# Gate and up halves of a tile's fourth hidden part in two PSUM banks, with the gate half signalled alone

### What does this kernel compute?

```python
x = x + xattn(layernorm(x), ctx, ctx)      # 8192 tokens of 256, 16 heads
x = x + ffn(layernorm(x))                  # 8 experts, 2 picked for each token
# ffn, for expert e:  h1 = x W1 + low-rank + b1;  h3 = x W3 + low-rank + b3
#                     g = silu(h1) * h3       (512 wide)
#                     y = g W2 + low-rank + b2
# out = sum over the two picked experts of gate * y
```

### What does the change do?

- TensorE: the up half of part 3 goes to another bank (`up_bank`, which is `bank[2]`, not used by the later tiles before); for later tiles the last matmul of part 3's gate half signals a new semaphore, `last_gate_ready`. In head tiles part 3 keeps its bank and its one signal.
- ScalarE: silu 3 of a later tile waits for `last_gate_ready` instead of `h_ready`. In all tiles silu 3 (and in head tiles `chain(3)`) stands ahead of high 2.
- VectorE: product 3 of a later tile waits for silu 3 and for `h_ready`, and reads `up_bank`. In all tiles product 3 (and `chain(3)`) stands ahead of low 2.

```diff
+    LAST = MC - 1
+    last_gate_ready = sem("f_last_gate_ready")
...
             for kind in range(2):
+                if b < 2:
+                    out = h_bank[b][:, kind, :]
+                elif m == LAST and kind:
+                    out = up_bank[:, 0:FT]
+                else:
+                    out = h_bank[b][:, kind * FT:kind * FT + FT]
                 for c in range(KC):
...
+                if m == LAST and kind == 0 and not from_head(T):
+                    ins.then_inc(last_gate_ready, 1)
             ins.then_inc(h_ready, 1)
...
         def gated(T, e, m):
-            act.wait_ge(h_ready, T * MC + m + 1)
+            if m == LAST and not from_head(T):
+                act.wait_ge(last_gate_ready, T + 1)
+            else:
+                act.wait_ge(h_ready, T * MC + m + 1)
...
             act_high(T, 1)
-            act_high(T, 2)
             gated(T, e, 3)
             chain(3)
+            act_high(T, 2)
             act_high(T, 3)
...
+        act.sem_inc(last_gate_ready, HEAD)
...
         def bank_of(T, m):                      # VectorE: the up half
+            if m == LAST:
+                return up_bank[:, 0:FT]
...
             dve.wait_ge(silu_ready, T * MC + m + 1)
+            if m == LAST and not from_head(T):
+                dve.wait_ge(h_ready, T * MC + MC)
...
             act_low(T, 1)
-            act_low(T, 2)
             product(T, e, 3)
             between(3)
+            act_low(T, 2)
             act_low(T, 3)
```

More of the change, by code:

```diff
@@ L276, in program @@
             act=[ct_hi[k][:].rearrange("p c t -> p (c t)").rearrange("p (m t) -> p m t", t=FT) for k in range(2)],
-            head_xt=head_xt, h_bank=[s_bank[0], s_bank[1], bank[0], bank[1]],
+            head_xt=head_xt, h_bank=[s_bank[0], s_bank[1], bank[0], bank[1]], up_bank=bank[2],
             y_bank=[pv_bank, st_bank[1]], low_bank=st_bank[0], last_use=last_use, bank_free=bank_free,
@@ L1374, in experts @@
     act_hi, act_lo = at["act"]
-    h_bank, y_bank = at["h_bank"], at["y_bank"]
+    h_bank, y_bank, up_bank = at["h_bank"], at["y_bank"], at["up_bank"]
     low_bank = at["low_bank"][:].rearrange("p c t -> p (c t)")
@@ L1570, in hidden @@
             for kind in range(2):
+                if b < 2:
[4 more added lines that the diff above has]
+                    out = h_bank[b][:, kind * FT:kind * FT + FT]
                 for c in range(KC):
                     col = (2 * kind + c) * 512 + m * P
-                    ins = halves_matmul(pe, h_bank[b][:].rearrange("p n t -> p (n t)")[:, kind * FT:kind * FT + FT]
-                                        if b < 2 else h_bank[b][:, kind * FT:kind * FT + FT],
-                                        (w[k][:, 0, col:col + P], w[k][:, 1, col:col + P]),
+                    ins = halves_matmul(pe, out, (w[k][:, 0, col:col + P], w[k][:, 1, col:col + P]),
                                         (src[:, c, :], src[:, KC + c, :]), c == 0, c == KC - 1)
+                if m == LAST and kind == 0 and not from_head(T):
+                    ins.then_inc(last_gate_ready, 1)
             ins.then_inc(h_ready, 1)
```

### What did one profiled run look like?

How to read it: one execution, slowest core, us unless ns; L and a number is a source line. 1 busy time by engine, 2 the same in 40 slices (tenths; PEclk the granted TensorE clock), 3 DMA queues, 4 the chain that set the end, 5 groups by cost and what they waited for, 6 DMA issues and landing times.

```text
span 1311.3 us, 34655 instructions
## 1 busy us (share of the span) xinstructions
PE 1247.3 (95%) x11734; PEld 950.9 (73%) x11734; DVE 1028.2 (78%) x3006; ACT 812.0 (62%) x1698; POOL 584.2 (45%) x742
## 2 busy tenths in 40 slices
PE   8799999999999999999998789999999999999997
PEld 6566666766667666676566568888888888888886
DVE  3779999999999999998776767767776767777664
ACT  5268777787777877778566435545555545555443
POOL 6213345554455544545316644444444443444444
PEclk9999999999999999999899889999999999999998
DMA  6678557566575664765546455555565656544444
GB/s 203 126 187 191 110 147 161 131 158 127 147 171 123 155 138 132 170 131 118 99 140 154 107 128 98 91 82 95 98 95 85 102 74 97 85 59 66 65 67 57
DMA packets 179617, 156.33 MB, mean 119 GB/s; under 512 B 105929, under 2 KB 161273, under 8 KB 175353
## 3 DMA queue, kind: packets, MB, share of 16 engines
q1 hardware_dynamic: 153586, 119.29, 41.9%
q0 software_dynamic: 25872, 35.01, 16.1%
HBM read 69.01 MB, written 66.51 MB: 103 GB/s over the span
## 4 chain that ended last, share of the span: by engine, by line
PE 84%; DMA 4%; DVE 4%; issue 4%; ACT 2%; POOL 2%; SPq 1%; POOLq 0%; ACTq 0%; DVEq 0%
PE pv_bank L836 10%; PE st_bank L820 9%; PE bank L82 8%; PE s_bank L805 8%; PE bank L83 8%; PE bank L84 8%; PE s_bank L82 4%; PE s_bank L83 4%; PE s_bank L84 4%; PE pv_bank L82 3%; PE bank L726 2%; DMA out_y<-y_out,f_token 2%; PE st_bank L83 2%; PE pv_bank L84 2%; PE st_bank L84 2%
## 5 line engine op out<-in xcount | busy, mean ns | idle before, releaser
L1060 DVE TENSOR_REDUCE maxes<-s_bank 128x2 f32<-128x512 f32 x512 | 345.8, 684 | 63.2 <-PE s_bank L805 57.2
L915 ACT ACTIVATE expo<-st_bank 128x512 f32<-128x512 f32 x512 | 300.5, 597 | 65.7 <-PE st_bank L820 63.6
L1544 POOL DMA_INDIRECT out_y<-y_out,f_token x136 | 216.4, 1591 | 25.4 <-issue 13.7
L805 PE MATMUL s_bank<-stack 65*128 65x256 bf16 x1024 | 198.6, 275 | 7.7 <-DVE maxes L1060 5.7
L820 PE MATMUL st_bank<-stack 67*128 67x256 bf16 x1024 | 198.5, 275 | 3.5 <-ACT expo L915 3.3
L1543 POOL TENSOR_TENSOR f_hold<-ones 128x1 f32<-128x1 f32 x136 | 64.3, 473 | 288.1 <-ACT y_out L1693 288.1
L1693 ACT ACTIVATE y_out<-y_sum,gate 128x256 f32<-128x256 f32 x136 | 61.7, 500 | 165.3 <-DVE y_sum L1805 149.5
L1746 DVE TENSOR_TENSOR ct_hi<-vals,ct_hi 128x256 bf16<-128x256 f32 x272 | 114.3, 421 | 43.5 <-ACT ct_hi L1664 33.9
L1664 ACT CAST ct_hi<-vals 128x256 bf16<-128x256 f32 x272 | 109.0, 401 | 62.4 <-DVE vals L1740 62.3
L1740 DVE SCALAR_TENSOR_TENSOR vals<-s_bank,b,vals 128x256 f32<-128x256 f32 x146 | 67.8, 483 | 99.3 <-ACT vals L1659 99.1
L82 PE MATMUL s_bank<-xt_hi,stack 128*128 128x256 bf16 x504 | 137.5, 273 | 7.9 <-issue 7.9
(11 more groups left out here) (236 smaller groups left out, 3073.6 us busy)
## 6 DMA issues: line engine op xcount, KB each, us to landing
stack<-qk_scratch SPq DMA_DIRECT2D x256, 128.0 KB, 4.7
qk_scratch<-qk SPq DMA_DIRECT2D x32, 512.0 KB, 3.9
x<-in_x SPq DMA_DIRECT2D x16, 512.0 KB, 7.2
ctx_in<-in_ctx SPq DMA_DIRECT2D x16, 512.0 KB, 8.0
out_y<-x SPq DMA_DIRECT2D x32, 256.0 KB, 6.5
expo<-in_w_units SPq DMA_DIRECT2D x18, 256.0 KB, 3.4
x<-in_w_units SPq DMA_DIRECT2D x18, 256.0 KB, 3.0
expert_rows<-padding SPq DMA_DIRECT2D x14, 260.0 KB, 4.5
```

What stands on the lines that cost most here:

```text
L805: ins = pe.matmul(s_bank[r % 2][:, n, :], stack[k][0:ROW_K, 0, h0 + n, a * P:(a + 1) * P], stack[k][0:ROW_K, 1, h0 + n, :], start=True, st ...
L915: act.activation(expo[:, s % E_RING], st_bank[s % 2][:], ACT.Exp, scale=SCALE).then_inc(exp_done, 1)
L1060: dve.tensor_reduce(maxes[:, t, h0:h0 + 2], s_bank[r % 2][:], AX_X, ALU.max).then_inc(max_done, 1)
L1544: pool.indirect_dma_start(out=dram["y"], out_offset=bass.IndirectOffsetOnAxis(ap=token[:, a:a + 1], axis=0), in_=y_out[:, a, :], in_offset ...
```

### How fast was the old version?

| | us |
|---|---|
| median of 3 runs | 1315.3 |
| lowest and highest | 1313.84 and 1320.32 |
| profiled execution, its own time | 1313.04 |
| span of that execution | 1311.3 |
| PE busy | 1247.3 (95%) |
| DVE busy | 1028.2 (78%) |
| ACT busy | 812.0 (62%) |
| POOL busy | 584.2 (45%) |

### What happened to the run time?

Faster: a run takes 1.1% less time than it did.

| | us |
|---|---|
| before, median of 4 runs | 1314.57 (1310.47 to 1320.32) |
| changed, median of 4 runs | 1299.47 (1298.14 to 1302.23) |
| ratio changed / before | 0.989, 95% interval 0.9865 to 0.9916 |
| profiled execution after, its own time and span | 1298.14 and 1296.4 |

The kernel is 15 us faster. A second set of runs of the same kernel gave 1298.03 against 1312.72, ratio 0.9875 (0.9848 to 0.9901).

What follows compares the result with a forecast made beforehand. TensorE's matmuls and waits bound it, with 84% of the chain. Profiled 1313.0 - 12.6 (later tiles' stall) + 0.4 (head) = 1300.8, plus 1.7 from profiled execution to median: 1302.5 us, range 1299.5 to 1309.

Steps and rivals of the forecast that it cites:

- The stall and its cause: Later tiles: TensorE's wait for low split 3 before the output's fourth part, 0.20 us in 63 tiles, 12.6 us, goes.
- Silu 3: ScalarE, later tiles: starts about 0.42 us before the output section instead of 0.23 behind it, 0.65 earlier.
- Product 3: VectorE, later tiles: starts 0.24 us behind the output section's start instead of 0.74, after waiting for the up half.
- The row with 0.38: Nearest row of a VectorE instruction that waited for a matmul, 0.38 us; taken as one end, with the mean used.
- The thin cover: Later tiles: low 2, moved behind product 3, is seen 0.16 to 0.23 us before the output's third part wants it.
- Low 3: VectorE, later tiles: seen at 1292.48, with 0.3 us to spare before the output's fourth part wants it at 1292.78.
- Order alone and signal alone: Part 3, later tiles: new order alone would gain little, early signal alone nothing, since high 2 stands in front.
- The second rival: Gate signal brings nothing; TensorE waits 0.31 us for the output's third part instead of 0.20 for the fourth: 1322; chance 0.06.
- No wait in its place: Later tiles: scatter and next input keep enough cover, 0.48 us and more; a rival doubted it, 1309 if half fail.
- VectorE's cover of 0.48: Later tiles: keep_token's cover against the scatter of the tile before, 0.68 us, shrinks by 0.20 to 0.48.
- The head: Five head tiles: low 2 behind `weigh` delays the slots and GpSimd's row scatters, +0.4 us, ends 0 and +0.9.
- the wait ahead of a tile's first load: TensorE at starts of tiles, mostly of experts: 10.7 us without a releaser, which the change does not touch.

### Why was the prediction right?

- **The number.** The median of 1299.47 lies at the lowest end of the range, and 0.5 below the 1300 to 1305 that the forecast had by itself. The forecast was 3.0 us too high: 2.7 because the later tiles gave 15.3 for 12.6, 0.4 because the median stood 1.3 above the profiled execution for the 1.7 put on it; the stretch ahead of the later tiles (0.8 for 0.4) and the end (0.35 shorter, not forecast) cancel.
- **The stall and its cause.** Right: it stood in each of 63 tiles and is gone in each. Its size was 0.20 from one tile's rows; the tile period fell by 0.21, since the first step after the wait was also 0.12 instead of 0.11. That is 13.2 for 12.6.
- **Silu 3.** Reckoned 0.42 ahead of the section, measured 0.44. It follows the gate half's last matmul by 0.32 and high 1 by 0.29; both were reckoned at 0.31.
- **Product 3.** Reckoned at 0.24 behind the section's start with 0.35 from the last matmul; measured 0.27, that is 0.38 (1276.37 to 1276.75). The row with 0.38 was the right one, not the mean. The difference of 0.07 to ScalarE's 0.31 stands behind a semaphore instruction on VectorE's queue, which takes the wait for the up half. In all 63 later tiles it runs 0.31 behind the up half's last matmul, and product 3 starts 0.07 behind it. The row has such an instruction ahead of it too, also 0.31 behind its matmul. So the extra wait has its own price, 0.07 us. The prediction left it inside the 0.31 to 0.38; the low split's cover took it up.

```profile
L1755 DVEq EVENT_SEMAPHORE  x63: 21/21/21, 783.4 to 1284.5; - x63
```

- **The thin cover.** Low 2 was to be seen 0.16 to 0.23 ahead of the third part. It ends at 1277.57 and is seen some 0.06 later, at 1277.63. The matmul is at 1277.79, so the cover is 0.16. It held in all 63 tiles. The order without the signal shows what happens when it does not.
- **Low 3.** To be seen 0.30 ahead; it ends 0.31 and is seen 0.25 ahead.
- **Order alone and signal alone.** The prediction said that the one would gain little and the other nothing. Little was too kind to the order alone, which loses 2.8 us. The second rival had the same mechanism and reckoned 0.31 lost ahead of the third part; the order alone lost 0.27. The signal alone brought nothing, as said.
- **No wait in its place.** For TensorE this held in the changed kernel. VectorE's cover of 0.48 was not there in every tile: keep_token waited in four of them, and in three other kernels one such wait reached TensorE.
- **The head.** +0.4 by a step on VectorE. The hold ahead of the row scatters on GpSimd, which waits for the slots, starts 0.38 later in the first profile (748.37 before, 748.75 after). But the head and the stages ahead of it vary by some us between executions, and no run tells a price.
- **What was missed.** The prediction set the wait ahead of a tile's first load (10.7 us) aside as one that the change does not touch. It did: the seven expert starts gave 1.8 us, through the lead that low 3 won ahead of the two reads of the bounds. This term and the 0.6 of the tile period are the whole difference between 12.6 and 15.3 in the later tiles, with 0.3 for three steps between tiles.

### What carries over to other kernels?

A handover that comes late behind the last product of a stage may need a signal on half of the product and a new order on every engine between; place each instruction with the measured starts, and see what cover the moved instruction has left. Of the 0.20 us the signal alone brought nothing, the signal with one engine's order 0.03, and both orders without the signal cost time. And where an engine has no releaser for its wait, look at the records of its instruction queue and at how far ahead of its engine it is: a wait that is released earlier can pay a second time where the queue has much to do. To hide reads of loop bounds they must stand where the queue has a long lead. Ahead of the loop, as tried here, it has none; between the parts of a tile's hidden section it might, which was not run.

### What did the runs show of the hardware?

- From the end of the last awaited instruction of a loop to the first matmul of the next expert TensorE took 1.77 to 1.84 us in nearly all starts of the kernels that read the bounds there (at most 1.91), with six matmuls or 0.66 us of work between. The two reads of a bound fill 1.23 us of it, with records of 0.30 us for each load and 0.64 us from the start of one to the start of the next. With the reads elsewhere the step at the start was 0.11 instead of 0.91 to 0.98.
- A VectorE instruction that waits for two engines had a semaphore instruction of its own ahead of it, and started 0.07 us behind that one, 0.38 behind the start of the last matmul.
- A VectorE copy of 128 x 512 f32 between SBUF tiles took 0.42 us, one of 128 x 128 0.22.
- ScalarE read the gate half in one bank while TensorE wrote the up half to another, and the matmul steps stayed at 0.109.
